# Two node stages of a graph network on one core: one waiting place a block on TensorE, deeper lags, more PSUM, and bursts of constant multiplications at their start

## What was changed

Both node stages get a new order. TensorE has one place a block at which it waits, for everything that its work in the step needs, and then issues transposes and mixes without a wait. The lags grow: transposes come three steps and mixes four steps after the normalisation, and results are taken up to five steps after. `h` has four buffers instead of two, `between` has two banks for the turned `h` instead of one, and `before_gnn0` has two PSUM tiles of two banks each for its mixes, whose columns are ordered so that one VectorE operation covers all 320. The first scaling moves from VectorE to ScalarE, with four multiplications in place of two on TensorE. The product of attributes and mask is made once, in `before_gnn0`, and is stored as two more columns of `base`, so that `between` loads no attributes. Each of the two stages begins with 16 multiplications of constants (bf16, 490 columns) into a bank that nothing reads, and with three more in each of the first six or four steps.

```diff
+def exists(b, nb):
+    return not isinstance(b, int) or 0 <= b < nb
+def pipeline(eng, nb, tail, step):
+    loop_blocks(eng, nb, step)
+    for b in range(nb, nb + tail):
+        step(b, b % LONG_UNROLL, b // LONG_UNROLL)
+def keep_busy(nc, C, bank, n):
+    for i in range(n):
+        nc.tensor.matmul(bank[:, 0:RANKED * C["blocks"]], C["ones"][:, :],
+                         C["block_ramp"][:, 0:C["blocks"] // 2, :].rearrange("p b c -> p (b c)"), start=True, stop=True)
...
         at = [a.sb(f"attr{i}", [P, 3]) for i in range(U)]
-        hs = [a.sb(f"h{i}", [P, D]) for i in range(2)]
...
         hT = [a.sb(f"hT{i}", [P, 2 * P]) for i in range(2)]
...
+        oo = [a.sb(f"out{i}", [P, 2 * D + 2]) for i in range(U)]
+        tmp = [a.sb(f"tmp{i}", [P, 2, D]) for i in range(2)]
...
-        sps = [a.ps(f"s{i}") for i in range(2)]
-        vps = [a.ps(f"v{i}") for i in range(2)]
+        mps = [a.ps(f"m{i}", 2 * BANK) for i in range(2)]
+        idle_ps = a.ps("idle")
         ld = [a.sem(f"loaded{i}") for i in range(U)]
         stx = [a.sem(f"stored{i}") for i in range(U)]
...
+        def part(v, i):
+            return mps[v][:, :].rearrange("p (l f) -> p l f", l=2)[:, :, i * D:(i + 1) * D]
...
             def mix(b, u, k):
                 v = u % 2
...
                 dve.wait_ge(halves, b + 1)
                 if not before(b, U):
                     dve.wait_ge(stx[u], k * 32)
...
+                out = oo[u][:, 0:2 * D].rearrange("p (l f) -> p l f", l=2)
+                nc.vector.scalar_tensor_tensor(out, part(v, 1), at[u][:, 1:2], tmp[v][:, :, :], ALU.mult, ALU.add).then_inc(sums, 1)
                 dve.wait_ge(sums, b + 1)
-                nc.vector.tensor_tensor(ob[u][:, :], ob[u][:, :], xin[u][:, :], ALU.add).then_inc(made, 1)
+                nc.vector.tensor_tensor(oo[u][:, D:2 * D], oo[u][:, D:2 * D], xin[u][:, :], ALU.add).then_inc(made, 1)
             def step(b, u, k):
...
+                if exists(b, nb):
+                    stats(b, u, k)
+                if not before(b, 1) and exists(shifted(b, u, k, -1, U)[0], nb):
+                    invert(*shifted(b, u, k, -1, U))
+                if exists(b, nb):
+                    aggregate(b, u, k)
+                if not before(b, 1) and exists(shifted(b, u, k, -1, U)[0], nb):
+                    norm(*shifted(b, u, k, -1, U))
+                if not before(b, 5):
+                    mix(*shifted(b, u, k, -5, U))
+            pipeline(dve, nb, 5, step)
...
+            def half(b, u, k):
+                act.wait_ge(mm, b + 1)
+                if not before(b, 2):
+                    act.wait_ge(sums, b - 1)
+                nc.scalar.activation(tmp[u % 2][:, :, :], part(u % 2, 0), ACT.Copy, scale=at[u][:, 0:1]).then_inc(halves, 1)
+            def mask(b, u, k):
+                if not before(b, U):
+                    act.wait_ge(stx[u], k * 32)
+                nc.scalar.activation(oo[u][:, 2 * D:2 * D + 2], at[u][:, 0:2], ACT.Copy, scale=at[u][:, 2:3]).then_inc(masked, 1)
             def step(b, u, k):
...
+                if not before(b, 3) and exists(shifted(b, u, k, -3, U)[0], nb):
+                    take_h(*shifted(b, u, k, -3, U))
+                if exists(b, nb):
+                    deviation(b, u, k)
+                if not before(b, 4):
+                    half(*shifted(b, u, k, -4, U))
+                if exists(b, nb):
+                    mask(b, u, k)
+            pipeline(act, nb, 4, step)
         @block.tensor
...
+            def mix(b, u, k):
+                v = u % 2
+                for i in range(2):
+                    out = mps[v][:, i * BANK:i * BANK + 2 * D].rearrange("p (a f) -> p a f", a=2)
+                    nc.tensor.matmul(out[:, :, 0:MS], hT[v][0:MS, 0:P],
+                                     Wn["s0"][0:MS, i * 2 * MS:(i + 1) * 2 * MS].rearrange("k (a f) -> k a f", a=2),
+                                     start=True, stop=True)
+                    last_ = nc.tensor.matmul(out[:, :, MS:D], hT[v][0:96, P:2 * P],
+                                             Wn["v0"][0:96, i * 192:(i + 1) * 192].rearrange("k (a f) -> k a f", a=2),
+                                             start=True, stop=True)
+                last_.then_inc(mm, 1)
+            def step(b, u, k):
+                turns = not before(b, 3) and exists(shifted(b, u, k, -3, U)[0], nb)
+                if turns:
+                    pe.wait_ge(h_ready, b - 2)
+                if not before(b, 4):
+                    pe.wait_ge(ev, b - 3)
+                if not before(b, 6):
+                    pe.wait_ge(sums, b - 5)
                 settle(pe, C)
-                nc.tensor.transpose(tps[v][0:96, 0:P], hs[v][:, 0:96], C["ident"][:, :])
-                nc.tensor.transpose(tps[v][0:96, P:2 * P], hs[v][:, MS:D], C["ident"][:, :]).then_inc(tr, 1)
...
+                if turns:
+                    transpose_h(*shifted(b, u, k, -3, U))
+                if not before(b, 4):
+                    mix(*shifted(b, u, k, -4, U))
+                if isinstance(b, int) and b < 6:
+                    keep_busy(nc, C, idle_ps, 3)
+            keep_busy(nc, C, idle_ps, 16)
+            pipeline(pe, nb, 4, step)
...
                 settle(pool, C)
-                pool.dma_start(rows(x1, b), o1[u][:, :]).then_inc(stx[u], 16)
-                pool.dma_start(rows(base, b), ob[u][:, :]).then_inc(stx[u], 16)
+                pool.dma_start(rows(x1, b), oo[u][:, 0:D]).then_inc(stx[u], 16)
+                pool.dma_start(rows(base, b), oo[u][:, D:2 * D + 2]).then_inc(stx[u], 16)
             loop_blocks(pool, nb, step)
...
-        ag, bs, at = several(U, "agg", [P, AGG0]), several(U, "base", [P, D]), several(U, "attr", [P, 3])
-        mT, hT, hs = several(2, "mT", [P, 4 * P]), several(2, "hT", [P, 2 * P]), several(2, "h", [P, D])
+        ag, bs = several(U, "agg", [P, AGG0]), several(U, "base", [P, D + 2])
+        mT, hT, hs = several(2, "mT", [P, 4 * P]), several(2, "hT", [P, 2 * P]), several(4, "h", [P, D])
         xo, mo = several(U, "x2", [P, D]), several(U, "mixed", [P, MIXED])
         mv, sd = several(2, "mv", [P, 2]), several(2, "sd", [P, 1])
-        am, st, rs, eps = a.sb("am", [P, 2]), a.sb("st", [P, 6]), a.sb("rs", [P, 1]), a.sb("eps", [P, 1])
+        st, rs, eps = a.sb("st", [P, 6]), a.sb("rs", [P, 1]), a.sb("eps", [P, 1])
         mps, ops = [a.ps(f"m{i}") for i in range(2)], [a.ps(f"o{i}") for i in range(2)]
-        hps, kps = a.ps("h"), [a.ps(f"k{i}") for i in range(2)]
+        hps, kps = [a.ps(f"turned{i}") for i in range(2)], [a.ps(f"k{i}") for i in range(2)]
         ld = [a.sem(f"loaded{i}") for i in range(U)]
         stx = [a.sem(f"stored{i}") for i in range(U)]
-        eps_ready, masked, first, x2_ready, stats_ready, inverse = (
-            a.sem(s) for s in ("eps_ready", "masked", "first", "x2_ready", "stats_ready", "inverse"))
+        eps_ready, first, x2_ready, stats_ready, inverse = (
+            a.sem(s) for s in ("eps_ready", "first", "x2_ready", "stats_ready", "inverse"))
         mtr, mev, mmm, var, root, h_ready, htr, hev, hmm, made = (
             a.sem(s) for s in ("mtr", "mev", "mmm", "var", "root", "h_ready", "htr", "hev", "hmm", "made"))
         block = ctx.enter_context(nc.Block())
...
+            def combine(b, u, k):
+                v = u % 2
+                dve.wait_ge(mmm, b + 1)
+                if not before(b, U):
+                    dve.wait_ge(stx[u], k * 32)
+                nc.vector.scalar_tensor_tensor(xo[u][:, :], ops[v][:, 0:D], bs[u][:, D:D + 1], bs[u][:, 0:D], ALU.mult, ALU.add)\
+                    .then_inc(first, 1)
+                dve.wait_ge(first, b + 1)
+                nc.vector.scalar_tensor_tensor(xo[u][:, :], ops[v][:, D:2 * D], bs[u][:, D + 1:D + 2], xo[u][:, :],
+                                               ALU.mult, ALU.add).then_inc(x2_ready, 1)
...
+            def step(b, u, k):
+                if exists(b, nb):
+                    combine(b, u, k)
                 if not before(b, 1):
...
+                    invert(*shifted(b, u, k, -1, U))
+                if exists(b, nb):
+                    stats(b, u, k)
                 if not before(b, 1):
                     norm(*shifted(b, u, k, -1, U))
...
+                if exists(b, nb):
+                    aggregate(b, u, k)
+            pipeline(dve, nb, 1, step)
         @block.scalar
...
             def step(b, u, k):
-                if not is_last(b, nb):
+                if not before(b, 1) and exists(shifted(b, u, k, -1, U)[0], nb):
+                    deviation(*shifted(b, u, k, -1, U))
+                if exists(shifted(b, u, k, 1, U)[0], nb):
                     take_sums(*shifted(b, u, k, 1, U))
...
+                if not before(b, 3) and exists(shifted(b, u, k, -3, U)[0], nb):
+                    take_h(*shifted(b, u, k, -3, U))
+                if not before(b, 4):
+                    outputs(*shifted(b, u, k, -4, U))
             take_sums(0, 0, 0)
...
```

(39 more changed lines are left out.)

## What the kernel has to compute

```python
h = jnp.maximum(_layernorm(x, axis=-1), 0.0)
# layer 0, per node: two linear mixes of h, gated by the attributes
s_s, s_v = (ssa + ssc, sva + svc)            # skip part, mixed from h
x1s, x1v = (l1a_s + l1c_s, l1a_v + l1c_v)    # what the edges gather
...
agg = jax.ops.segment_sum(edge_feat, edge_dst, num_segments=n) / np.sqrt(NUM_NEIGHBORS)
m_s, m_v = (l2a_s + l2c_s, l2a_v + l2c_v)    # linear mixes of agg
o_s, o_v = fctp_scalar_attr(m_s, m_v, sym_mask, Ws_l3, Wv_l3)
out_s = C_S * s_s + C_X * o_s
out_v = C_S * s_v + C_X * o_v
...
x = x + layer_0
h = jnp.maximum(_layernorm(x, axis=-1), 0.0)
skip_s = s @ W_skip0                          # layer 1, per node, from this h
s = s @ W_nl0
v = jnp.einsum('nmi,mk->nki', v, W_nl1)
...
```

## The kernel as it stood

| what | value |
|---|---|
| median of the measured runs | 7547.4 us |
| the profiled execution | 7564.2 us, its span 7562.6 us |
| mean granted TensorE clock over the span | 0.919 |
| TensorE (PE) busy over the span | 6960.2 us, 92% |
| VectorE (DVE) busy | 6056.8 us, 80% |
| ScalarE (ACT) busy | 4675.0 us, 62% |
| GpSimd (POOL) busy | 3696.0 us, 49% |
| TensorE's work in `before_gnn0` | from 556 to 879 us |
| TensorE's work in `between` | from 3219 to 3678 us |

### One profiled run, no edit

How to read it: one execution, slowest core, us unless ns; L and a number is a source line. 1 busy time by engine, 2 the same in 40 slices (tenths; PEclk the granted TensorE clock), 3 DMA queues, 4 the chain that set the end, 5 groups by cost and what they waited for, 6 DMA issues and landing times. The chain is left out here.

```text
span 7562.6 us, 170982 instructions
## 1 busy us (share of the span) xinstructions
PE 6960.2 (92%) x30467; PEld 4725.5 (62%) x30467; DVE 6056.8 (80%) x16520; ACT 4675.0 (62%) x17460; POOL 3696.0 (49%) x4040
## 2 busy tenths in 40 slices
PE   3929899999999999899899999999999799999997
PEld 2303355555555555478788888888888555555557
DVE  5768688888888888644577777777777699999995
ACT  1922277777777777533355555555555599999983
POOL 0003377777777777422377777777777400000002
PEclk8955599999999999855699999999999899999998
DMA  0032233333333333833466666666665488888878
GB/s 21 0 119 76 65 74 75 78 79 80 82 84 85 86 88 89 51 121 117 124 192 190 189 187 186 183 185 183 178 182 165 117 251 250 250 255 247 252 234 269
DMA packets 1133135, 1085.63 MB, mean 144 GB/s; under 512 B 419409, under 2 KB 1040757, under 8 KB 1132365
## 3 DMA queue, kind: packets, MB, share of 16 engines
q1 hardware_dynamic: 938972, 630.56, 31.5%
q0 software_dynamic: 194096, 454.39, 20.5%
HBM read 724.70 MB, written 622.82 MB: 178 GB/s over the span
## 5 line engine op out<-in xcount | busy, mean ns | idle before, releaser
L1539 POOL DMA_INDIRECT edge_gath<-x,edge_src x1760 | 1710.5, 972 | 600.7 <-issue 530.1
L2042 POOL DMA_INDIRECT rows_by_source<-route_row,route_at x1760 | 1712.2, 973 | 573.3 <-issue 518.4
L2170 PE MATMUL edge_a<-edge_row,edge_hot 128*128 128x384 f32 x3904 | 1331.8, 494 | 87.7 <-ACT edge_row L2111 80.7
L2111 ACT ACTIVATE edge_row<-edge_row 128x32 f32<-128x32 f32 x5856 | 1274.8, 308 | 141.3 <-DMA edge_row<-rows_by_source 136.4
L1677 PE MATMUL edge_a<-edge_msg,edge_hot 128*128 128x384 f32 x3520 | 1267.8, 504 | 0.7 <-DVE edge_acc L1614 0.7
L2170 PEld LDWEIGHTS edge_a<-edge_row,edge_hot 128*128 128x128 f32 x3904 | 703.6, 189 | 715.4 <-issue 265.2
L1677 PEld LDWEIGHTS edge_a<-edge_msg,edge_hot 128*128 128x128 f32 x3520 | 640.1, 192 | 703.7 <-issue 355.6
L1570 ACT ACTIVATE edge_msg<-edge_ws,edge_ids 128x64 f32<-128x64 f32 x3520 | 882.7, 335 | 1.1 <-DVE edge_ws L1649 1.1
L1438 POOL DMA_DIRECT2D out<-node_out x98 | 52.9, 540 | 1533.2 <-DVE node_out L1376 1527.6
L1994 PE MATMUL route_w<-all_fc,route_hid 128*128 128x224 f32 x3520 | 744.1, 354 | 0.3
L1693 PEld LDWEIGHTS edge_w<-all_fc,edge_hid 100*128 100x128 f32 x3520 | 604.9, 192 | 153.4 <-ACT edge_hid L1578 39.3
(11 more groups left out here) (277 smaller groups left out, 12865.1 us busy)
## 6 DMA issues: line engine op xcount, KB each, us to landing
edge_row<-rows_by_source SPq DMA_DIRECT2D x488, 650.0 KB
agg<-edge_acc SPq DMA_DIRECT2D x1368, 192.0 KB
route_node<-mixed SPq DMA_DIRECT2D x880, 80.0 KB
route_feat<-in_feat SPq DMA_DIRECT2D x880, 64.0 KB
node_agg<-agg SPq DMA_DIRECT2D x196, 192.0 KB
edge_gath<-x,edge_src POOLq DMA_INDIRECT x1760
rows_by_source<-route_row,route_at POOLq DMA_INDIRECT x1760
mixed<-node_mixed POOLq DMA_DIRECT2D x98, 176.0 KB
```

The source lines that it names most:

```text
L1539: pool.indirect_dma_start(out=gath[u % SLOTS][:, j, :], out_offset=None, in_=x1, in_offset=bass.IndirectOffsetOnAxis(ap=src[u][:, j:j + 1] ...
L2042: pool.indirect_dma_start(out=rows_b, out_offset=bass.IndirectOffsetOnAxis(ap=at[u][:, j:j + 1], axis=0), in_=row[u][:, j, :], in_offset=N ...
L2111: last_ = nc.scalar.activation(triple(u, YSH)[:, j, c, :], row[u][:, j, B_Y:B_Y + MV], ACT.Copy, scale=direction(u, c, c + 1)[:, j, :])
L2170: last_ = nc.tensor.matmul(aps[u][:, 0:AGG1], hot[v][:, j, :], row[u][:, j, B_W2V:WIDE], start=j == 0, stop=j == TILES - 1)
```

## Timing with the edit

The kernel now needs 3.6% less time.

The changed kernel takes 7276.0 us (median of four runs, 7264.9 to 7279.4) against 7549.0 us, a ratio of 0.9635 with a 95% interval of 0.962 to 0.965. The profiled execution has a span of 7277.7 us and a mean granted clock of 0.971 instead of 0.919.

The account below looks back on a forecast made before the run. The prediction took TensorE at half clock to bound both stages; a raised clock would save 127 us and 189 us, less 26 us for start, bursts and tail, 290 us in all, giving 7260 us, range 7200 to 7430.

Parts of the forecast that it names:

- its price for stages that stay at half clock: Both stages: clock falls back to 0.50 after the bursts, first stage about 0.4 us a block longer, about 7590 us; slower: 0.08.
- the deeper lags with one wait a block to keep it: Both changed stages: after the bursts lift the clock from 0.50, deeper lags and one wait a block hold it up.
- The first stage's bound: First stage: 2.0 us a block with waits, VectorE 1.8 us with stalls, TensorE 1.75 us; 127 us off.
- The mis-sized term: First stage: TensorE needs an estimated 1.75 us a block at the raised clock, with twice as many mixing weight loads.
- The second stage's chain: Second stage: VectorE's work, deviation and copy, about 3.2 us, plus one TensorE step fill two periods: 2.75 us a block.
- The sum: Both stages: 127 us and 189 us off, 316 us together, less 26 us, leaving 290 us off.
- The two TensorE terms: TensorE's work a block at the raised clock: 1.75 us in the first stage, 2.33 us in the second.
- the allowance: Both stages: 26 us taken from the gain for the start, the bursts and the longer tail.
- The third node stage, the prediction's sign that the clock can be held,: Third node stage, same form with waits of its own: holds clock 1.00 with TensorE 78% busy.

## Afterwards

### Why the prediction was right in size, and which of its steps were not

- **The cause of the gain is TensorE's clock.** Both stages ran at 1.2 GHz with TensorE 98 to 99% busy, and run at 2.4 GHz after. The bursts, the multiplications of constants at the start of either stage, lift it: with them taken out the changed kernel took 7589.8 us, slower than before (7545.4 us beside it), with both stages at 0.50. The prediction had this, and its price for stages that stay at half clock (7590 us, 0.4 us more a block in the first stage) came out as that run: 3.74 instead of 3.30 us a block.
- **The Trainium skill** says on its page "TensorE: Matmul & The Clock Gate", section "What's actually happening", that "the default state is throttled, and activity releases the throttle". The bursts agree: within each the clock went from 0.50 to 1.00. The two stages' own work does not: without bursts TensorE was busy for 366 of 367 us in the first stage and the clock stayed at 0.50. Here the measurement decides.
- **The step that failed: "the deeper lags with one wait a block to keep it".** One wait a block keeps nothing: with the waits put back to each piece of work the clock stayed at 1.00 (0.99 in the second stage), and the kernel took 7221.8 us, some 50 us less than the change. The deeper lags are not needed in the second stage: with the bursts alone in the old order it held 0.99 and took 331.6 us against 326.6. In the first stage they are needed, but together with VectorE's shorter work. With bursts and lags but VectorE's old load the kernel took 7429.0 us, with bursts and the shorter VectorE work but the old lags 7427.8 us; in both TensorE idled once for 1.17 to 1.23 us and the clock fell to 0.50 for the rest of the stage. That this idle time is the cause is argued: after single ones of 1.28 and 1.51 us in the edge stages the clock stayed at 1.00. And the run with VectorE's old load kept the single waiting place, at which the idle time stood.
- **The first stage's bound.** The prediction took 2.0 us a block, set by VectorE at 1.8 us with waits, with TensorE at 1.75 us. It came to 2.09 us, set by TensorE, which was busy all the time; VectorE was busy 150 of 190 us, 1.64 us a block. So the figure came near by luck, from the wrong engine. The mis-sized term is TensorE's. Half of the old 3.30 us is 1.65 us, which left 0.1 us for the added work; that took 0.44 us a block at half clock (3.74 less 3.30). And the same instructions take 3.74 us at half clock and 2.09 us at the full clock, a factor of 1.79, not 2.
- **The second stage's chain.** The prediction had it right that the next waiting place hangs on VectorE's combine, the deviation and the copies: 3.2 us forecast, 3.10 us measured. TensorE's step was taken as half of the old one, 2.33 us, and measured 2.66 us, so the period was 2.89 us and not 2.75 us.
- **The sum.** The forecast was 127 and 189 us off, less 26 us for the start, the bursts and the longer tail: 290 us. With the measured periods the two stages would give 119 us ((3.30 - 2.09) x 98) and 175 us ((4.68 - 2.89) x 98); they gave 114.5 and 166.1 us, 280.6 us together, so the start, the bursts and the tail cost 13 us. The two TensorE terms made the forecast 22 us too large and the allowance made it 13 us too small. That these errors go against each other is luck, and with it the time came to 7276.0 us against 7260 us.
- **The third node stage, the prediction's sign that the clock can be held,** was read at its end alone. The kernel before has no burst there, and its rows show both clocks:

```profile
core 0: us, PE busy (x) PEld busy (x) DVE busy (x) ACT busy (x) POOL busy (x), PEclk, DMA share, GB/s
7368.00:7410.00 42.00, 40.73 (x195) 39.92 (x195) 15.61 (x64) 13.77 (x36) 8.16 (x15) 0.50 0.86 254
7411.00:7450.00 39.00, 31.94 (x263) 29.03 (x261) 23.32 (x96) 16.79 (x48) 12.95 (x24) 1.00 0.96 298
```

There the clock rose after 42 us at 0.50, with the stage's own work alone. In the two changed stages without bursts it did not rise in 367 and 457 us.

What stays open: why the two stages' own multiplications do not lift the clock while the bursts and the third stage's do, what in the first stage's idle times lets it fall, and whether longer bursts would have carried that stage in its old order past its first idle times. None of this was tried.

### What to carry to other kernels

Read the granted clock of each stage before counting its work: the first stage's new work, with TensorE fully busy either way, took 3.74 us a block at 0.50 and 2.09 us at 1.00. Sixteen large multiplications of constants, some 6 us, lifted the clock; what the few more in the first steps add was not measured. Whether the clock then stays depended on the stage. The first kept it only where VectorE was faster than TensorE at its full clock and the lags left blocks in hand; the second kept it in the old order too, with TensorE idle for 30 of 296 us. Keep each wait at the work that needs it: one common waiting place cost 40.7 us here, since it made transposes wait for a chain that they did not depend on.

### What the runs showed of the hardware that I had not expected

- One and the same stream of TensorE work holds either clock. In the first stage it ran 367 us at 0.50 while fully busy, and, after the bursts, 209 us at 1.00 while fully busy.
- One idle time of about 1.2 us, shortly after the bursts, was followed by 0.50 for the remaining 350 us of the stage, although TensorE was 98% busy in them. In the changed kernel's second stage idle times of about 0.6 us came again and again, the longest ahead of its last blocks at 0.78 us, and the clock stayed at 1.00; so it did after single ones of 1.28 and 1.51 us in the edge stages.
- A doubled clock shortened float32 multiplications of 128 to 192 columns with their weight loads by 1.79 times (3.74 to 2.09 us a block) in the first stage.
- The third node stage of the kernel before, with no burst, ran 42 us at 0.50 with TensorE 97% busy and went to 1.00 by itself.
